# Norm sums in four narrow column tiles with their scales spread by DMA, chunks written out, and a new order, in a chunked RWKV-7 and mixture-of-experts kernel

**Trace summary.** How to read it: one execution, slowest core, us unless ns; L and a number is a source line. 1 busy time by engine, 2 the same in 40 slices (tenths; PEclk the granted TensorE clock), 3 DMA queues, 4 the chain that set the end, 5 groups by cost and what they waited for, 6 DMA issues and landing times.

```text
span 1261.6 us, 17218 instructions
## 1 busy us (share of the span) xinstructions
PE 1069.5 (85%) x4211; PEld 528.6 (42%) x4211; DVE 878.1 (70%) x2155; ACT 665.9 (53%) x967; POOL 845.0 (67%) x1141
## 2 busy tenths in 40 slices
PE   2556688989898998989799998989899998988877
PEld 1133334444444444444444444444444444444433
DVE  3256686877878686877778786787778687876421
ACT  1524173746566383746557383647557383744352
POOL 0167676868777776878677776878677677877210
PEclk9967598989899898989899897989899898989898
DMA  2222212131312212031311212131311213131000
GB/s 103 39 37 51 34 36 35 17 73 17 69 25 53 40 17 63 15 74 17 72 21 45 47 17 59 17 75 17 64 28 44 48 17 64 17 63 17 17 9 8
DMA packets 81165, 49.87 MB, mean 40 GB/s; under 512 B 9148, under 2 KB 74684, under 8 KB 80968
## 3 DMA queue, kind: packets, MB, share of 16 engines
q1 hardware_dynamic: 81096, 49.17, 19.7%
HBM read 11.38 MB, written 4.19 MB: 12 GB/s over the span
## 4 chain that ended last, share of the span: by engine, by line
PE 66%; DVE 22%; issue 6%; ACT 4%; DMA 1%; SPq 0%; POOL 0%; DVEq 0%; ACTq 0%; POOLq 0%
PE sa_ps L338 12%; PE pre_a L298 9%; PE fin_a L479 8%; PE fin_b L479 8%; PE pre_b L298 6%; DVE state L779 6%; DVE s_a L769 5%; DVE upd L775 4%; PE mid_ps L298 4%; PE fin_b L488 3%; PE mid_ps L433 3%; PE fin_a L298 2%; PE o_ps L331 2%; PE fin_b L457 1%; PE fin_b L298 1%
## 5 line engine op out<-in xcount | busy, mean ns | idle before, releaser
L965 POOL TENSOR_TENSOR plus_kv<-state,kv 128x128 f32<-128x128 f32 x512 | 282.0, 551 | 258.2 <-DVE state L779 233.2
L338 PEld LDWEIGHTS sa_ps<-s_a,con 128*128 128x128 f32 x1024 | 191.1, 208 | 352.0 <-DVE s_a L769 267.6
L338 PE MATMUL sa_ps<-s_a,con 128*128 128x128 f32 x1024 | 242.8, 322 | 82.1 <-DVE s_a L769 79.6
L775 DVE TENSOR_TENSOR upd<-sa_ps,b_t 128x128 f32<-128x128 f32 x512 | 147.9, 289 | 198.5 <-PE sa_ps L338 190.0
L942 POOL TENSOR_TENSOR kv<-val_rep,k_t 128x256 f32<-128x256 f32 x256 | 232.4, 908 | 33.3 <-DMA val_rep<-val_c 33.3
L957 POOL TENSOR_TENSOR s_r<-state,r_t 128x256 f32<-128x256 f32 x256 | 225.3, 880 | 1.3 <-DVE state L779 1.3
L779 DVE TENSOR_TENSOR state<-upd,plus_kv 128x128 f32<-128x128 f32 x512 | 190.1, 371 | 19.4 <-POOL plus_kv L965 2.0
L769 DVE TENSOR_TENSOR s_a<-state,a_t 128x128 f32<-128x128 f32 x512 | 177.0, 346 | 19.1 <-DVE state L779 1.7
L479 PE MATMUL fin_b<-h_e,mat 128*128 128x512 f32 x256 | 133.3, 630 | 2.0 <-ACT pick L678 2.0
L508 ACT ACT_TABLE_LOAD x103 | 132.1, 1283 | 1.8
L479 PE MATMUL fin_a<-h_e,mat 128*128 128x512 f32 x256 | 126.5, 599 | 0.0
(11 more groups left out here) (189 smaller groups left out, 1791.9 us busy)
## 6 DMA issues: line engine op xcount, KB each, us to landing
val_rep<-val_c SPq DMA_DIRECT2D x512, 64.0 KB, 2.4
x_in<-xT SPq DMA_DIRECT2D x16, 256.0 KB, 2.8
x_res<-xT SPq DMA_DIRECT2D x16, 256.0 KB, 2.9
outT<-res SPq DMA_DIRECT2D x16, 256.0 KB, 2.0
mat<-mats SPq DMA_DIRECT2D x1, 2306.0 KB
con<-consts SPq DMA_DIRECT2D x1, 584.0 KB, 3.6
hid<-b SPq DMA_DIRECT2D x3, 8.0 KB
vec<-vecs SPq DMA_DIRECT2D x1, 11.5 KB, 3.6
```

Of the source, the lines that this page charges most:

```text
L338: mm(sa_ps[:, 0:STATE], k("sum8"), s_a[:], start=True, stop=True).then_inc(s["sa"], 1)
L775: tt(ib(upd[:]), ib(sa_ps[:, 0:STATE]), over_i(b_t[c.slot][:, t * B:(t + 1) * B]), ALU.mult).then_inc(s["upd"], 1)
L965: tt(plus_kv[:, (t % 2) * STATE:(t % 2 + 1) * STATE], st(t), kv[:, at:at + STATE], ALU.add).then_inc(s["plus_kv"], 1)
```

**Old kernel.**

| | before |
|---|---|
| time, median of 3 runs | 1262.86 us (1260.15 to 1266.98) |
| profiled execution: time, span | 1263.76 us, 1261.6 us |
| PE busy | 1069.5 us (85%) |
| DVE (VectorE) busy | 878.1 us (70%) |
| POOL (GpSimd) busy | 845.0 us (67%) |
| ACT (ScalarE) busy | 665.9 us (53%) |
| chain that ended last | PE 66%, DVE 22%, issue 6%, ACT 4%, DMA 1% |
| 128-partition 512-column product with `mean`, or `sum8` (pre_b) | 96 records (two each), 641 ns mean |
| mean granted TensorE clock | 0.912 |

**Computes.**

```python
x = x + attn(layernorm(x)); x = x + ffn(layernorm(x))
def attn(x):                       # H = 16 heads of N = 8
    x = ln(x, ln_pre); xn = ln(x, ln_attn); dx = shift(xn) - xn
    r, k, v = (xn + dx * x_r) @ W_r, (xn + dx * x_k) @ W_k, (xn + dx * x_v) @ W_v
    w_log = -softplus(-(w0 + tanh((xn + dx * x_w) @ w1) @ w2)) - 0.5
    a = sigmoid(a0 + (xn + dx * x_a) @ a1 @ a2); g = sigmoid((xn + dx * x_g) @ g1) @ g2
    kk = k * k_k / max(norm_of_head(k * k_k), 1e-12); k = k * (1 + (a - 1) * k_a)
    for t in range(512):           # state 8 x 8 for each sequence and head
        state = state * decay + (state @ -kk) outer (kk * a) + v outer k
        o[t] = state @ r
    o = group_norm(o) + (r * k * r_k).sum(head) * v
    x = x + o * g @ W_o
    xf = ln(x, ln_ffn); kf = xf + (shift(xf) - xf) * ffn_x_k
    return x + square(relu(kf @ W_ffn1)) @ W_ffn2
def ffn(x):
    e = argmax(x @ W_router); h = gelu(x @ W1[e] + b1[e])
    return layer_norm(h @ Wo + bo + x, eps=1e-12)
```

**Modification.** The variance sums of the five layer norms (j0, j1, fj, ej, lj) and the head sums of the key norm (kks) are each made by four matmuls of 32 output rows and 128 columns, one for each quarter of the columns, into four row groups of a bank. Ln and Exp then work on 128 columns, and SyncE spreads the resulting rows over the channels by four DMAs; VectorE waits for these. The group norm keeps its full matmul, now in another bank. The loop is replaced by writing out all chunks. The first x is loaded ahead of the constants, and the weights are turned and centered between the first norms. AT is a new table.

```diff
 AT = {
-    "c0": -32, "x_in": -29, "sq0": -28, "j0": -23, "rs0": -22, "x1": -21, "xh0": -20, "c1": -20, "sq1": -20,
-    "j1": -19, "rs1": -17, "xh1": -17, "xn": -15, "dx": -15, "wa": -14, "mix_r": -14, "mix_k": -13, "k": -13,
...
-    "r": -8, "rec": -8, "g1": -8, "kk": -8, "rkb": -7, "k_t": -7, "kki": -7, "a_t": -7, "rkb_ps": -5,
...
+    "c0": -31, "sq0": -31, "x_in": -31, "rs0": -31, "j0": -30, "d_rs0": -25, "xh0": -24, "x1": -23, "c1": -22,
+    "j1": -21, "sq1": -19, "rs1": -19, "d_rs1": -18, "xh1": -17, "xn": -16, "wa": -16, "dx": -16, "th_w": -16,
+    "key": -16, "mix_k": -15, "k": -15, "mix_r": -15, "mix_g": -14, "w2": -14, "th_d": -14, "mix_v": -13,
+    "rk": -13, "kks": -12, "val_c": -11, "v": -11, "val": -10, "val_sb": -10, "d_rk": -10, "k2": -9,
+    "cum": -9, "rep": (-8, 3, 3, 12), "r": -8, "k_t": -7, "kk": -7, "a_t": -7, "p": -6, "rkb": -6, "g1": -4,
...
+    "x2": 41, "fc": 41, "fsq": 41, "fj": 44, "frs": 45, "xf": 48, "d_frs": 48, "x2x": 49, "fxh": 49, "kf": 53,
+    "f1": (53, 55, 55, 55), "hid": (53, 56, 56, 59), "f2": (56, 57, 57, 57), "y1": 58, "ec": 58, "ej": 58,
+    "d_ers": 60, "esq": 60, "ers": 60, "h": 61, "router": 62, "best": 63, "onehot": 63, "masks": 63,
...
+    "act": (72, 78, 79, 81), "y1b": 78, "mo": (81, 82, 83, 84), "lsq": 85, "y2": 86, "lj": 87, "d_lrs": 88,
+    "lrs": 90, "lxh": 91, "res": 92, "store": 95,
 }
...
-            for c in range(FIRST, LOOP_START):
-                iteration(Chunk(0, c))
-            loops = (CHUNKS - 1 - LOOP_START) // RING
-            with eng.Fori(LOOP_START, LOOP_START + RING * (loops - 1) + 1, RING) as first:
-                for n in range(RING):
-                    iteration(Chunk(first, n))
-            for c in range(LOOP_START + RING * loops, LAST + 1):
+            for c in range(FIRST, LAST + 1):
                 iteration(Chunk(0, c))
...
         def _(sp):
+            sp.dma_start(x_in[0][:], xT[:, 0:COLS]).then_inc(s["x_in"], 16)
             sp.dma_start(con[:], consts).then_inc(s["consts_in"], 16)
...
+            def over_channels(c, name, to, free=(), heads=None):
+
+                waits = [(s[n], settled(sp, (c + back).count())) for n, back in free if c.has(-back)]
+                now = settled(sp, c.count())
+                for done, n in waits:
+                    sp.wait_ge(done, n)
+                sp.wait_ge(s["row_" + name], now)
+                for g in range(4):
+                    if heads:
+                        rows = row[name][32 * g:32 * g + H, :].unsqueeze(1).broadcast_to([H, N, QCOLS])
+                        sp.dma_start(to[:, g * QCOLS:(g + 1) * QCOLS], rows).then_inc(s[name], 16)
+                    else:
+                        rows = row[name][32 * g:32 * g + 32, :].unsqueeze(1).broadcast_to([32, 4, QCOLS])
+                        sp.dma_start(to[:, g * QCOLS:(g + 1) * QCOLS], rows).then_inc(s[name], 16)
...
+                if at == AT["d_rs0"]:
+                    over_channels(c, "rs0", rs_p, [("kk", -1)])
+                if at == AT["d_rs1"]:
+                    over_channels(c, "rs1", rs_p, [("xh0", 0)])
+                if at == AT["d_rk"]:
+                    over_channels(c, "rk", rs_p, [("xh1", 0)], heads=True)
+                if at == AT["d_frs"]:
+                    over_channels(c, "frs", rs_m, [("gxh", 0)])
+                if at == AT["d_ers"]:
+                    over_channels(c, "ers", rs_f, [("lxh", -1)])
+                if at == AT["d_lrs"]:
+                    over_channels(c, "lrs", rs_f, [("h", 0)])
...
+            def sums(bank_, first, which, of, name):
+
+                for g in range(4):
+                    last = mm(bank_[32 * g:32 * g + 32, first:first + QCOLS], k(which, 0, 32),
+                              of[:, g * QCOLS:(g + 1) * QCOLS], start=True, stop=True, skip_group_check=True)
+                last.then_inc(s[name], 1)
...
                 if at == AT["j0"]:
                     pe.wait_ge(s["sq0"], c.count())
                     if c.has(1):
                         pe.wait_ge(s["gate"], (c + -1).count())
-                    one(pre_b[:], k("mean"), sq_p[:], "j0")
+                    sums(pre_b, 0, "mean32", sq_p, "j0")
+                    if not c.has(1):
+                        turn_weights()
...
-                    one(pre_b[:], k("mean"), sq_p[:], "j1")
+                    sums(pre_b, 0, "mean32", sq_p, "j1")
...
-                    one(pre_b[:], k("sum8"), sq_p[:], "kks")
+                    sums(pre_b, 0, "sum8k", sq_p, "kks")
...
-                    one(var_ps[:], k("mean8"), sq_m[:], "gj")
+                    one(mid_ps[:], k("mean8"), sq_m[:], "gj")
...
-                    one(var_ps[:], k("mean"), sq_m[:], "fj")
+                    sums(var_ps, 0, "mean32", sq_m, "fj")
...
-                    one(fin_b[:], k("mean"), sq_f[:], "ej")
+                    sums(fin_b, 0, "mean32", sq_f, "ej")
...
-                    one(fin_b[:], k("mean"), sq_f[:], "lj")
+                    sums(fin_b, 0, "mean32", sq_f, "lj")
...
+            def rsqrt_row(c, var, eps, n_in, n_ln, name, scale=1.0):
+
+                if c.has(1):
+                    act.wait_ge(s[name], (c + -1).count(64, 64))
+                act.wait_ge(s[n_in], c.count())
+                f(row[name][:], var, ACT.Ln, bias=eps, scale=scale).then_inc(s[n_ln], 1)
+                act.wait_ge(s[n_ln], c.count())
+                f(row[name][:], row[name][:], ACT.Exp, scale=-0.5).then_inc(s["row_" + name], 1)
...
-                    rsqrt(c, pre_b[:], eps_sq, lv_p[:], rs_p[:], "j0", "ln0", "rs0", scale=1.0 + 1e-5)
+                    rsqrt_row(c, pre_b[:, 0:QCOLS], eps_sq, "j0", "ln0", "rs0", scale=1.0 + 1e-5)
...
                 if at == AT["xh0"]:
-                    dve.wait_ge(s["rs0"], c.count())
+                    dve.wait_ge(s["rs0"], c.count(64, 64))
                     if c.has(1):
                         dve.wait_ge(s["xn"], (c + -1).count())
                     tt(xh_p[:], pre_a[:], rs_p[:], ALU.mult).then_inc(s["xh0"], 1)
+                    if not c.has(1):
+                        weights()
```

More of the change, by code:

```diff
@@ L67 @@
 _at = 0
-for _name, _w in [("center", C), ("mean", C), ("mean8", C), ("center8", C), ("sum8", C), ("sum8v", C), ("ident", C),
+for _name, _w in [("center", C), ("mean32", 32), ("mean8", C), ("center8", C), ("sum8", C), ("sum8k", 32), ("sum8v", C), ("ident", C),
                   ("gather", N * 32), ("rank", 4 * E)]:
@@ L157, in build @@
         xf_now, xf_past, x2x = sb("xf_now", COLS), sb("xf_past", B + COLS), single("x2x", COLS)
-        sq_p, lv_p, rs_p, xh_p = (sb(n, COLS) for n in ("sq_p", "lv_p", "rs_p", "xh_p"))
+        sq_p, rs_p, xh_p = (sb(n, COLS) for n in ("sq_p", "rs_p", "xh_p"))
+        row = {n: sb(f"row_{n}", QCOLS) for n in ("rs0", "rs1", "rk", "frs", "ers", "lrs")}
         dx = sb("dx", COLS)
@@ L195, in build @@
         bf = lambda b: b[:].bitcast(BF16)
-        names = """x_in x_res stored consts_in w_in consts_ready
-            wo_turned wo_sb wo_c wv_turned wv_sb wv_c bo_c c0 sq0 j0 ln0 rs0 xh0 x1 c1 sq1 j1 ln1 rs1 xh1 xn carry dx mix_k mix_v mix_r mix_g
+        names = """x_in x_res stored consts_in w_in b1_in tiles made
+            wo_turned wo_sb wo_c wv_turned wv_sb wv_c bo_c c0 sq0 j0 ln0 rs0 row_rs0 xh0 x1 c1 sq1 j1 ln1 rs1 row_rs1 xh1 xn carry dx mix_k mix_v mix_r mix_g
             wa th_w low_a k key v val_c val_rep0 val_rep1 val_mm val r rec g1 th_g w2 th_d dec a2 th_a cum p inv_p
-            sqk kks lnk rk kk kki b_t a_t ka_f k2 k_t r_t rkb rkb_ps bonus bonus_b g2 gate
+            sqk kks lnk rk row_rk kk kki b_t a_t ka_f k2 k_t r_t rkb rkb_ps bonus bonus_b g2 gate
             state s_a sa plus_kv upd kv s_r o
-            gsq gj gln grs gxh gaff gg wo x2 x2x fc fsq fj fln frs fxh xf_now xf_past fcarry kf
+            gsq gj gln grs gxh gaff gg wo x2 x2x fc fsq fj fln frs row_frs fxh xf_now xf_past fcarry kf
             f1 relu hid
-            f2 y1 y1b ec esq ej eln ers h router best eq score best2 onehot masks h_e pick_ps pick moe act
-            mo y2 lsq lj lln lrs lxh res""".split()
+            f2 y1 y1b ec esq ej eln ers row_ers h router best eq score best2 onehot masks h_e pick_ps pick moe act
+            mo y2 lsq lj lln lrs row_lrs lxh res""".split()
         s = {n: sem("s_" + n) for n in names}
@@ L248, in _ @@
             sp.dma_start(mat[:], mats).then_inc(s["w_in"], 16)
-            sp.wait_ge(s["consts_ready"], 1)
+            sp.wait_ge(s["tiles"], 1)
             for n in range(3):
-                sp.dma_start(b1_rows[32 * n:32 * n + E, :], b1_in).then_inc(s["w_in"], 16)
+                sp.dma_start(b1_rows[32 * n:32 * n + E, :], b1_in).then_inc(s["b1_in"], 16)
+            def over_channels(c, name, to, free=(), heads=None):
[11 more added lines that the diff above has]
+                        sp.dma_start(to[:, g * QCOLS:(g + 1) * QCOLS], rows).then_inc(s[name], 16)
             def replicate(c, q):
@@ L270, in work @@
                         replicate(c, q)
```

(149 more changed lines are left out.)

39 lines of the change are left out of this document (7 added, 32 removed), and 3 rows, old and new, of the table AT.

**Estimate beforehand.** The prediction took TensorE to set the pace in mid-run, with the chain of waits through the scan matmul and wide matmuls ahead of it. Its terms, -44 - 11 - 7 + 11 = -51 us, gave about 1212 us, range 1184 to 1242.

**Outcome.** New time over old: 0.9698, so faster.

The changed kernel took 1225.37 us (median of four runs, 1223.86 to 1228.33) against 1264.12 us for the kernel before (four runs, 1260.15 to 1266.98). The ratio is 0.9698, 95% interval 0.9665 to 0.9732: 38.8 us, or 3%, faster.

A forecast was written before the change was run, and what follows sets the result against it.

The forecast's parts named there:

- TensorE's work: Mid-run scan: six wide norm matmuls per chunk become narrow, freeing 3.4 us of PE per chunk; 44 us counted as gain.
- the price: Six norm sums per chunk: 6 x 0.57 = 3.4 us of PE freed per chunk, 55 us over 16 chunks.
- the discount: Mid-run scan: VectorE's share of a scan step hides one matmul, so 80% of 55 us counts, 44 us.
- The places for the transfers: Mid-run: new places leave three to six scan steps, over 6 us, per transfer, so it should be hidden.
- The prediction's rival: Mid-run: SyncE's queue and in-order VectorE stall at six scales per chunk, 0.9 us each, 86 us, 1298 us; slower 0.06.
- The loop: Jumps back: writing out the loop removes VectorE's idle time of about 3 us, four times, 11 us.
- The start: Head: first centering matmul near 8 instead of 23.39 us, 15 us, less 2.7 us in each of three norms: net -7 us.
- The tail: Tail: three more exposed norms (frs, ers, lrs) lose 3.6 us each, +11 us.

**Why the prediction was nearly right, and which step it missed.**

**The main cause of the measured outcome.** The kernel got 38.8 us faster (1264.1 to 1225.4 us), and nearly all of that is the written-out loop and the new start; the narrow norm sums won 36.6 us and the new table, in which their transfers are hidden, lost 32.5 us of it again. Writing out the loop alone, in the kernel before, took the time from 1263.7 to 1249.8 us. With the new start and the other bank of the group norm too, but the old table and the old norms, it was 1229.5 us; no run parts the start from the bank. From there the new table with the old norms made it 1262.0 us, 32.5 us slower, and the narrow norms in that table made it 1225.4 us, 36.6 us faster. The norms and the table together thus bring 4 us, and the ranges of those two kernels overlap (1226.95 to 1231.25 us and 1223.86 to 1228.33 us), so that even this is not clear of noise. As tried, the narrow norms couldn't be had without the new table: in the old one, with each transfer right behind its Exp and a store ahead of one of them, the kernel took 1490.3 us. Other places for the transfers in the old table weren't tried, so this shows that the old order doesn't hide them, and not that only this new one can.

The spans of the profiled executions, cut at the first and the last scan step, in us:

| step | head | scan | tail | span |
|---|---|---|---|---|
| before | 63.4 | 1119.6 | 78.6 | 1261.6 |
| loop written out | 63.9 | 1107.3 | 78.6 | 1249.8 |
| new start, group norm in another bank | 46.5 | 1101.5 | 77.7 | 1225.6 |
| new table | 43.7 | 1133.7 | 81.1 | 1258.6 |
| narrow norms and transfers: the whole change | 49.5 | 1088.8 | 85.2 | 1223.5 |

**TensorE's work: the price right, the discount right by luck.** The prediction put the six narrow sums at 3.4 us less TensorE work per chunk, took a fifth off because VectorE's share of a scan step would hide it, and got 44 us in the scan. With all six norms put back, TensorE was busy 54.9 us longer, which is 3.4 us per chunk, and the scan was 44.9 us longer. But the fifth wasn't lost where the prediction had it. The chunks 3 to 13 were each 3.4 us longer, on average, with nothing hidden; the first three chunks together were only 3.7 us longer and the last 32 steps not at all. Nearly all of the 3.4 us (3.37 us) lies in six steps of the chunk, each one or two behind the place of a sum. One of them is step 12, behind the second norm's sum, here with the full sum and then with the narrow one (start us, us, what):

```profile
564.12 1.12 PE L302 MATMUL pre_b<-sq_p,con 128*128 128x512 f32 x2
565.09 1.02 PE L499 MATMUL fin_a<-h_e,mat 128*128 128x512 f32 x2
565.94 0.38 PE L351 MATMUL sa_ps<-s_a,con 128*128 128x128 f32 x2
566.37 0.29 DVE L811 TENSOR_TENSOR upd<-sa_ps,b_t 128x128 f32<-128x128 f32 x1 [1.77 <-PE sa_ps L351]
```

```profile
551.17 0.40 PE L319 MATMUL pre_b<-sq_p,con 128*32 128x128 f32 x8
551.50 1.12 PE L511 MATMUL fin_a<-h_e,mat 128*128 128x512 f32 x2
552.47 0.38 PE L363 MATMUL sa_ps<-s_a,con 128*128 128x128 f32 x2
552.89 0.29 DVE L815 TENSOR_TENSOR upd<-sa_ps,b_t 128x128 f32<-128x128 f32 x1 [1.13 <-PE sa_ps L363]
```

The scan matmul sa_ps stands behind the sum on TensorE, and VectorE waits 1.13 us for it instead of 1.77 us. The lighter Ln and Exp on ScalarE came in with the same edit, and no run parts the two; here the wait is for TensorE.

**The places for the transfers, the step that failed.** The prediction noted that the new places leave three to six scan steps for each transfer and that it would be hidden. It was: with all transfers left out the scan was 1088.5 us instead of 1088.8 us. But it took those places to be free. With the old norms they cost 33.0 us of the span, 32.2 us of it in the scan. The sum had no term for the new table at all, and that is what it lacked. The prediction's rival, transfers that aren't hidden at 0.9 us each, didn't come with the new table; in the old one, where they weren't hidden, VectorE waited 260.8 us for them, 2.7 us each. The mean distances between the starts of successive s_a over chunks 3 to 13 show where the table acts, at some steps of the chunk (us):

| step | 3 | 8 | 10 | 15 | 17 | 23 | 25 | 27 | all 32 |
|---|---|---|---|---|---|---|---|---|---|
| old table, old norms | 1.52 | 1.52 | 2.47 | 1.52 | 1.95 | 3.35 | 4.58 | 1.93 | 69.54 |
| new table, old norms | 2.63 | 2.48 | 1.52 | 1.96 | 3.60 | 2.39 | 3.19 | 3.10 | 71.70 |
| new table, narrow norms | 1.75 | 2.48 | 1.53 | 2.16 | 3.60 | 2.39 | 3.26 | 2.33 | 68.26 |

Of the steps shown the new table is shorter at 10, 23 and 25 and longer at the others, most of all at step 17, which is 3.60 us with the narrow norms too. Steps 3 and 27 lose most of their extra length with the narrow norms, so part of the table's 33.0 us is the full sums' own: the 33.0 us and the 44.9 us hold for this order of steps, table first, and only their difference holds without it. The changed kernel's trace shows the reason at step 17, VectorE's operations from one s_a to the next:

```profile
629.63 0.29 DVE L809 TENSOR_TENSOR s_a<-state,a_t 128x128 f32<-128x128 f32 x1
629.84 0.94 DVE L847 SCALAR_TENSOR_TENSOR mix_k<-dx,vec,xn 128x512 f32<-128x512 f32 x1
630.71 1.21 DVE L847 SCALAR_TENSOR_TENSOR mix_r<-dx,vec,xn 128x512 f32<-128x512 f32 x1
631.84 0.68 DVE L898 TENSOR_TENSOR y_m<-mid_ps,rs_m 128x512 f32<-128x512 f32 x1
632.44 0.27 DVE L815 TENSOR_TENSOR upd<-sa_ps,b_t 128x128 f32<-128x128 f32 x1
632.75 0.45 DVE L819 TENSOR_TENSOR state<-upd,plus_kv 128x128 f32<-128x128 f32 x1
633.23 0.29 DVE L809 TENSOR_TENSOR s_a<-state,a_t 128x128 f32<-128x128 f32 x1
```

Three 512-column operations stand between s_a and upd (mix_k and mix_r of one chunk, y_m of another, at -15 and 49 of the table), so VectorE, which waits for nothing in it, and not TensorE, sets this step. For the other steps it wasn't tried which entry costs.

**The loop, right and a little small.** The prediction gave the jumps back 11 us, the idle time of VectorE ahead of the first scan operation; writing out the loop alone gave 13.9 us of time and 11.8 us of span. The four steps with a jump alone became 10.6 us shorter.

**The start, right in kind, too small.** The prediction took 15 us for the earlier first matmul and 8 us back for three transfers, net 7 us. Beside the old norms the new start, with the other bank of the group norm, gave 24.2 us of span. The head got 17.4 us shorter, since the first centering matmul began at 6.18 us and not at 23.39 us (8 us was assumed). Another 5.8 us came in the scan, 4.2 us of it in its first two chunks, and 0.9 us in the tail; the prediction had no term for either, and their cause wasn't tested. The narrow norms took 5.8 us of the head back, 1.9 us each instead of 2.7 us.

**The tail, too dear.** Three exposed norms were to cost 11 us; the narrow norms cost 4.1 us there. The chain of waits of the tail shows two transfers, those of ers and lrs; that of frs is not on it, although VectorE waited 8.1 us for it. Even one on the chain isn't worth its length: with the norm of ers alone put back the tail was 0.5 us shorter.

Put together: the forecast sum was -51 us. The norms in the scan came out 0.9 us better, the loop 0.8 us, the start 11.4 us and the tail 6.9 us; the table, forecast at 0, cost 33.0 us. That is -38 us, as measured. That the total came within 13 us is luck: the start and the tail came out 18.3 us better than forecast, and that stood against one missing cost of 33.0 us.

**What to carry to other kernels.**

Moving work to an asynchronous path (here six chains of issue and landing per chunk, 4.1 us where one was measured) is priced in two parts: what the engine is relieved of, and what the new order costs in which the latency is hidden. The second part is read by counting, in each slot of the new order, each in-order engine's operations: here the slot with three wide VectorE operations took 3.60 us, where the shortest slots take 1.52 us. And a wait that the chain of waits shows is not yet a cost: take the same wait out of the kernel before calling it one. Here a transfer on the chain in each chunk could go without any gain in the scan.

**What the runs showed of the hardware.**

- Leaving out 384 transfers of 64 KB moved the scan by 0.3 us, although the data queue took 30% of the DMA engines' time with them. The median transfer landed 2.1 us (2.4 us for the key norm's) after its issue. The Trainium skill, "DMA: Bandwidth & Descriptors", "Anatomy of one DMA — SWDGE (gpsimd) path", gives a DMA issued by GpSimd a fixed cost of about 2.0 us, most of it the receipt of the write, and the bytes at 436 GB/s on top. An estimate by it for 64 KB is 2.15 us. The 2.1 us here, issued by SyncE, agree with that, and the key norm's 2.4 us are a little longer.
- A wide matmul right behind narrow ones showed 1.05 us instead of 0.86 us, and narrow sums 0.36 us behind a wide matmul but 0.22 us behind other narrow ones. The Trainium skill, "TensorEngine Tiling (Array Packing)", "Key Properties", says that a change of tiling mode drains the engine. Both differences agree with that. By these rows narrow matmuls are cheapest beside other narrow ones, here right behind the read-out's.
- At four of the loop's jumps VectorE stood idle, 11.0 us in all and up to 3.0 us at once, and the steps there took 4.8 to 5.1 us instead of 2.2 us. The kernel with all chunks written out was 1.1% faster.
- Where VectorE waited for all six transfers in nearly every chunk, 260.8 us in all, the mean granted clock was 0.816 instead of 0.91.
